# Score tiles in ten units, the maxima's rows issued ahead of a subtraction, and the places of routing in two parts

**Profiler page.** The page is one execution under the profiler, slowest core; times in us unless marked ns, Lnnn a source line. Parts: engine busy times, 40 slices in busy tenths (PEclk is TensorE's granted clock), DMA queues, the critical chain, the costliest instruction groups (busy, mean ns, idle before and its releaser), DMA issues.

```text
span 2126.3 us, 43124 instructions
## 1 busy us (share of the span) xinstructions
PE 1842.9 (87%) x13796; PEld 1185.5 (56%) x13796; DVE 1527.3 (72%) x4803; ACT 907.5 (43%) x1958; POOL 719.2 (34%) x1043
## 2 busy tenths in 40 slices
PE   4426999999999999998999999899999889998775
PEld 2313565555555555555556555555655577776554
DVE  6887788787887788787787878778786133333777
ACT  2202454444444444444444444444444434443333
POOL 2201223222332232233222223322223445554776
PEclk8756999999999999999999999999999999999999
DMA  9947898889888889888888898889886465666887
GB/s 308 348 124 193 223 249 237 224 240 248 246 241 232 242 225 251 238 241 238 232 228 243 240 249 235 232 232 247 238 233 183 123 184 175 188 181 155 247 257 218
DMA packets 504287, 482.05 MB, mean 227 GB/s; under 512 B 42146, under 2 KB 473586, under 8 KB 504066
## 3 DMA queue, kind: packets, MB, share of 16 engines
q1 hardware_dynamic: 447938, 408.02, 68.4%
q0 software_dynamic: 28448, 44.76, 8.4%
q10 hardware_dynamic: 27680, 26.52, 3.9%
HBM read 278.64 MB, written 199.89 MB: 225 GB/s over the span
## 4 chain that ended last, share of the span: by engine, by line
PE 53%; DVE 16%; DMA 11%; issue 11%; POOL 6%; SPq 1%; ACT 1%; POOLq 0%; DVEq 0%; ACTq 0%
PE bank L787 10%; PE bank L759 8%; PE bank L813 8%; PE bank L963 6%; DMA kept<-mrow 5%; PE bank L763 4%; DVE dump L1396 4%; POOL arena L715 3%; PE bank L974 3%; PE bank L845 3%; PE bank L762 3%; DVE columns L1417 3%; PE bank L836 3%; DMA arena<-expert_out,idx 2%; DVE bias_sb L1408 2%
## 5 line engine op out<-in xcount | busy, mean ns | idle before, releaser
L1125 ACT ACTIVATE kept<-bank 128x512 f32<-128x512 f32 x1024 | 607.2, 597 | 782.5 <-PE bank L763 770.1
L1396 DVE CUSTOM_DVE_ANT_1 dump<-bank,arena 128x512 bf16<-128x512 f32 x1024 | 664.3, 687 | 230.1 <-PE bank L787 173.6
L787 PE MATMUL bank<-kept 96*128 96x128 bf16 (+4 forms) x3072 | 371.0, 263 | 5.3 <-DVE mwin L1396 5.3
L759 PE MATMUL bank<-ident,arena 128*128 128x128 f32 x1536 | 353.5, 284 | 1.2 <-ACT kept L1125 0.9
L1408 DVE SCALAR_TENSOR_TENSOR bias_sb<-tri,bank 128x129 f32<-128x129 f32 x1024 | 286.1, 347 | 67.5 <-PE bank L802 66.2
L604 POOL TENSOR_TENSOR parts<-columns,parts 128x512 bf16<-128x512 f32 x96 | 111.6, 1163 | 611.1 <-DVE parts L1419 610.8
L759 PEld LDWEIGHTS bank<-ident,arena 128*128 128x128 f32 x1536 | 193.2, 142 | 206.5 <-ACT kept L1125 115.1
L787 PEld LDWEIGHTS bank<-kept 96*128 96x128 bf16 (+1 forms) x3072 | 196.9, 102 | 171.3 <-issue 112.8
L762 PE MATMUL bank<-kept 98*128 98x64 bf16 (+3 forms) x1024 | 282.0, 275 | 0.0
L763 PE MATMUL bank<-kept 98*128 98x448 bf16 (+3 forms) x1024 | 281.4, 275 | 0.0
L813 PE MATMUL bank<-kept,vals 128*17 128x512 f32 x2048 | 277.3, 614 | 0.7 <-ACT kept L1125 0.7
(11 more groups left out here) (146 smaller groups left out, 2536.4 us busy)
## 6 DMA issues: line engine op xcount, KB each, us to landing
arena<-bias_rows SPq DMA_DIRECT2D x128, 768.0 KB, 9.1
kept<-qk_parts SPq DMA_DIRECT2D x192, 384.0 KB, 7.6
bias_rows<-bias_sb SPq DMA_DIRECT2D x128, 516.0 KB
qk_parts<-parts SPq DMA_DIRECT2D x96, 384.0 KB
qk_parts<-parts SPq DMA_DIRECT2D x96, 256.0 KB
expert_out<-arena SPq DMA_DIRECT2D x144, 128.0 KB
arena<-bias_rows SPq DMA_DIRECT2D x256, 64.0 KB, 8.8
qk_parts<-parts SPq DMA_DIRECT2D x96, 128.0 KB
```

Source lines behind the costliest of these rows:

```text
L759: pe.matmul(bank[:, c0:c0 + P], rows, one, is_transpose=True, start=i == 0, stop=True, skip_group_check=i > 0)
L787: mm = pe.matmul(bank[to, c0:c0 + m], q[:, h, rows], k[:, X, h, j0:j0 + m], start=True, stop=True)
L1125: a.activation(probs[:, J % 2, h], ST[un % 2][:, :], ACT.Exp).then_inc(S("exp_done"), 1)
L1396: v.tensor_tensor_reduce(dump[:, un % 2].rearrange("p (a c) -> p a c", a=2), FB[un % 3][:, :].rearrange("p (a c) -> p a c", a=2), near_and ...
```

**Timings so far.**

- time, median of 3 runs: 2121.7 us (2121.54 to 2127.74)
- the profiled execution: 2127.99 us, its span 2126.3 us
- busy share of the span: TensorE, VectorE, ScalarE, GpSimd: 87%, 72%, 43%, 34%
- 150 to 1480 us: span, TensorE busy, VectorE busy, granted clock, DMA share: 1330.00 us, 1226.19 us, 1054.93 us, 0.97, 0.86
- 1000 to 1063 us: granted clock: 0.92
- 1063 to 1125 us: granted clock: 1.00
- one maximum of a score tile (L1396): 687 ns, 1024 times
- one subtraction of low parts on GpSimd (L604): 1163 ns, 96 times

**Task.**

```python
xn = layernorm(x)                                    # x: 16 x 512 x 256
q, k, v = split(xn @ in_proj_weight.T + in_proj_bias)  # 16 heads of 16
scores = (q / 4) @ k.T                               # 512 x 512 per head
bias = take_along_axis((q / 4) @ rel_pe.T, clip(j - i, -64, 64) + 64)
s = (softmax(scores + bias) @ v) @ out_w.T + out_b
top2 = top_k(sigmoid(xn @ gate_w + gate_b), 2)       # 16 experts
f = xn + shared_mlp(xn) + sum(weight * expert_mlp(xn) for the two)
x = x + s * silu(f)
```

**Patch.** The sixteen score tiles of a pass go into units 0 to 9, and the split and the transposition of the maxima into units 9 and 10. GpSimd issues the maxima's four DMAs ahead of the second item's subtraction, where it did so ahead of the third's, and ahead of all stores of the attention output, where it did so between two pairs. `place` is cut into `ranks_in_order`, which stays after the first shortened pass with the clearing of two of four windows, and `places`, which comes after the third with the clearing of the other two. SyncE and GpSimd wait for the routing where they first need it.

```diff
-        S_AT = spread([2, 1, 2, 1, 2, 1, 2, 1, 2, 1, 1], 0)
-        MAX_AT, TURN_MAX_AT = 10, 11
+        S_AT = spread([2, 1, 2, 1, 2, 2, 1, 2, 1, 2], 0)
+        MAX_AT, TURN_MAX_AT = 9, 10
...
                 if s.rb:
                     q = (s.qd + 2) % NQ
+                    if s.G == 0:
+                        sp.wait_ge(S("routed"), 1)
...
-            def tables_used():
-                sp.wait_ge(S("routed"), 1)
-
-            bodies(sp, emit, {1: rows_stored, 3: tables_used})
+            bodies(sp, emit, {1: rows_stored})
...
                     for c in range(3):
-                        if c == 2 and s.p1:
+                        if c == 1 and s.p1:
                             store_maxima(s)
                         split_low(s, c)
                 if not s.last:
                     spread_rows(s)
-                if s.oproj:
-                    store_attention(s, (2, 3))
                 if s.p1 and not s.proj:
                     store_maxima(s)
                 if s.oproj:
-                    store_attention(s, (4, 5))
+                    store_attention(s, (2, 3, 4, 5))
...
+                if s.b == 0 and s.qd == 2:
+                    scatter_ready()
...
-            bodies(pool, emit, {3: scatter_ready})
+            bodies(pool, emit)
...
-            def finish_route():
-                place()
+            def clear_windows(quads):
+                first = HI - QH
+                for q in quads:
+                    v.memset(win[0:CLIP, q, first:HI, P:EPITCH], 0.0)
+                    ins = v.memset(win[CLIP:P, q, first:HI, 0:P], 0.0)
+                return ins
+
+            def start_route():
+                ranks_in_order()
                 dve.wait_ge(S("tri_done"), 1)
                 for u in range(2):
                     dve.wait_ge(S(f"xn_out{u}"), 16 * NB // 2)
                     dve.wait_ge(S(f"xT_out{u}"), 16 * NB // 2)
-                first = HI - QH
-                for q in range(NQ):
-                    v.memset(win[0:CLIP, q, first:HI, P:EPITCH], 0.0)
-                    v.memset(win[CLIP:P, q, first:HI, 0:P], 0.0)
-                ins = v.memset(arena[:, FAR_ZEROS:FAR_ZEROS + EPITCH], 0.0)
-                ins.then_inc(S("routed"), 1)
+                clear_windows(range(2))
+                link(v.memset(arena[:, FAR_ZEROS:FAR_ZEROS + EPITCH], 0.0))
+
+            def finish_route():
+
+                places()
+                clear_windows(range(2, NQ)).then_inc(S("routed"), 1)
                 dve.wait_ge(S("routed"), 1)
...
-            def place():
+            def ranks_in_order():
...
                 link(ins)
+
+            def places():
+                shift = P.bit_length() - 1
                 for k, oh in ((0, oh1), (1, oh2)):
                     link(v.tensor_tensor(oh, oh, g1, ALU.mult))
...
-            bodies(dve, emit, {1: finish_route})
+            bodies(dve, emit, {1: start_route, 3: finish_route})
```

More of the change, by code:

```diff
@@ L679, in gather_rows, with scatter_ready @@
                                      bass.IndirectOffsetOnAxis(ap=order[:, n:n + 1], axis=0)).then_inc(S(f"xs_in{u}"), 16)
+            def scatter_ready():
+                pool.wait_ge(S("routed"), 1)
+                pool.wait_ge(S("order_zeroed"), 16)
+                for u in range(2):
+                    pool.wait_ge(S(f"xn_out{u}"), 16 * NB // 2)
             def spread_rows(s):
```

**Predicted.** TensorE was taken to set the pace in the attention passes. From 2121.7 us, less 20 (waits), 12 (clock) and 8 (start), plus 10 (VectorE), came about 2092 us, range 2068 to 2112 us.

**Outcome.** Change in run time: +1.4%.

The changed kernel takes 2157.03 us (median of 4 runs, 2146.49 to 2160.7) against 2124.66 us (2121.54 to 2127.74); the ratio is 1.0136, 95% interval 1.0107 to 1.0166. The profiled execution took 2160.7 us, its span 2158.9 us.

What follows compares the result with a forecast made beforehand.

Steps and rivals of the forecast that it cites:

- the subtraction of 1.16 us as taken out of the maxima's chain: GpSimd in passes with projections: a subtraction of 1.16 us leaves the chain ahead of the maxima's rows.
- strongest way to a slower time: Attention passes: TensorE waits 0.69 us for VectorE in 62 passes, 43 us, giving 2145 us; slower by over 0.3%: chance 0.06.
- the forecast gain of 30 us: Whole kernel: 2121.7 us less 20, 12 and 8 us, plus 10 us, to about 2092 us.
- The chain of the maxima starts earlier: Attention passes: the chain from the maxima to their rows starts one unit, some 1.3 us, earlier.
- the 10 us that the prediction took back for VectorE: Units 4 and 5: four maxima beside the normalisation mostly fit VectorE's waits; 10 us charged as a loss.
- The stops at the heads of passes: TensorE's first transposed score tile waits for the maxima's rows, 32.1 us in all; about 20 us was to go.
- The 12 us that the clock was to give back: After stops at the heads of passes the granted clock falls, costing some 25 us; 12 us was to return.
- The start: Ahead of the first full pass: places and half the clearing leave TensorE's path; of about 16 us, 8 is kept.

**Why the prediction was wrong.**

**The main cause.** The change moves GpSimd's second subtraction of low parts (1.16 us) behind the four issues of the maxima's rows, and there it runs at the time at which VectorE splits the third item. While the two overlap, VectorE's cast does not get on: 29 casts took 1.18 us in place of 0.42 us, 21.9 us in all, and the split of the third item, 1.62 us before, took 2.34 us in the mean of the 29 passes from 250 us on. Behind it wait the bias tiles, and TensorE for them at the end of the pass: 40.4 us in all from 200 to 1480 us, against 21.4 us where the subtraction was held until that split was over. With it so held, and the rest of the change as it is, the kernel took 2129.0 us, a ratio of 1.0005 to the kernel before, where the changed kernel has 1.0136. With the maxima's rows issued ahead of the third subtraction again, as before, and the rest of the change kept, it was 1.0052.

**The step that failed first.** The prediction counted the subtraction of 1.16 us as taken out of the maxima's chain, and so as a gain, and didn't ask where it would go: it put the price of its new place at nothing, and the runs show some 28 us (2157.0 us, and 2129.0 us with the subtraction held). GpSimd is 34% busy, but what it does lies beside VectorE's work, and moving it changed which of VectorE's operations it meets. Nor did the prediction's strongest way to a slower time name this: it charged 43 us for TensorE's waits for VectorE's maxima. Waits of that size are there (39.8 us ahead of the transposition), but the denser units, which bring them, save nearly as much elsewhere and cost 0.3% when made alone. With the subtraction held the kernel is still no faster than before; why the forecast gain of 30 us did not come either is told below.

**The chain of the maxima starts earlier: mostly wrong.** The prediction had it start one unit, 1.3 us, earlier. In a pass without projections of queries and keys and without the output's, VectorE ended the split of the maxima at the same point as before. The timelines of ScalarE and VectorE show the first exponential of that pass and the last operation of the split, first before and then after the change:

```profile
1193.78 0.60 ACT L1125 ACTIVATE kept<-bank 128x512 f32<-128x512 f32 x1 [0.51 <-PE bank L763]
...
1206.55 0.17 DVE L1484 TENSOR_TENSOR mparts<-mwin,mhigh 128x16 f32<-128x16 f32 x1
```

```profile
1218.76 0.60 ACT L1124 ACTIVATE kept<-bank 128x512 f32<-128x512 f32 x1 [0.23 <-PE bank L762]
...
1231.58 0.17 DVE L1494 TENSOR_TENSOR mparts<-mwin,mhigh 128x16 f32<-128x16 f32 x1
```

From the exponential's start to the start of the split's last operation it is 12.77 us before and 12.82 us after. VectorE is idle for only 1.3 of these 13 us in either kernel (the median of such passes), so denser tiles find it busy. Its pace is not all that holds the point there: with each maximum over half the columns, 0.42 us in place of 0.69 us, the median was 12.98 us. In the passes with projections the medians are 15.8 to 15.9 us before and 15.8 us after; only in those with the output projection did the point come earlier, 13.69 us in place of 15.22 us. What did come earlier in the pass shown is the transposition, because TensorE now stops for it instead of doing other work first; TensorE's timeline in the same pass, before and after:

```profile
1207.64 0.27 PE L929 MATMUL bank<-ident,mparts 128*32 128x128 f32 x1
```

```profile
1231.80 0.28 PE L928 MATMUL bank<-ident,mparts 128*32 128x128 f32 x1 [0.97 <-DVE mparts L1494]
```

Before the change the transposition (L929) starts 1.09 us after the start of the split's last operation, and in the changed kernel (L928) 0.22 us after it, with TensorE idle for 0.97 us. Over the passes this wait comes to 39.8 us, four times the 10 us that the prediction took back for VectorE.

**The stops at the heads of passes: right, the gain behind them not.** Where the first transposed score tile waits for the maxima's rows, TensorE was to wait about 20 of 32.1 us less; the wait shrank to 3.1 us. But the denser units, taken alone, give a ratio of 1.0032: the new stop ahead of the transposition costs what the old stop at the head did. The 12 us that the clock was to give back did not come either: from 250 to 1600 us the granted clock is 0.99 before and after the change. With the denser units alone, and with the whole change but the subtraction held back, it is 1.00, and neither kernel was faster than the one before (ratios 1.0032 and 1.0005).

**The start: mis-sized.** Moving the places of routing behind the third shortened pass was to save 8 us of the 16 us that it takes off the path to TensorE's first tile. ScalarE's first exponential comes at 174.5 us in place of 191.6 us, 17.2 us earlier, but the first full pass takes 35.5 us in place of 23.4 us, since the maxima on VectorE wait behind the places until 183.7 us. The third full pass begins at 233.9 us in the kernel with the denser units alone, and with the places in two parts at 230.6 us in the changed kernel, at 232.2 us in that without the new order in the projecting passes, and at 233.4 us in that with the subtraction held back: the places in two parts are worth 0.5 to 3.3 us there.

**Which operations are held up.** In the trace of the changed kernel VectorE's maxima, which read a bank, average 689 ns where a subtraction on GpSimd runs beside them and 687 ns where none does; for bias tiles it is 347 and 349 ns. The cast, from buffer to buffer, takes 1178 and 421 ns, and in the changed kernel with the old units put back VectorE's subtraction of two buffers went from 693 to 1889 ns, in the mean of the eight that met GpSimd's. Not all that reads a buffer is held up: in the kernel before, a reduction of one buffer (L1317) took 406 to 413 ns in four meetings and 420 ns at most elsewhere. The Trainium skill says this of the hardware in "Advanced Engine Details and Errata", section "VectorE Performance Modes": VectorE's second port to the buffers is shared with GpSimd, so that GpSimd's instructions and VectorE's in a two-port mode block each other. The trace agrees for VectorE's cast, 1178 against 421 ns; in which mode the cast ran it does not show. The Trainium skill's page "SBUF — State Buffer", section "Terms", says that the one that loses the shared pair of ports is blocked fully for the other's whole instruction; the trace bears that out in all 29 meetings, where the cast ended 0.29 us after GpSimd's subtraction did.

**What to carry to other kernels.**

Before an operation of GpSimd is moved, look at which of VectorE's operations will run at its new time; here a cast from buffer to buffer took nearly three times as long (1178 against 421 ns), and so did a subtraction of two buffers, while those that read a bank ran beside it unharmed. Putting a producer's tiles closer together brings its consumer's end no nearer if the consumer is busy nearly throughout; an engine that works in order then only stops earlier, and loses the work that it did in the meantime. A stop that vanishes from a list of waits isn't a gain until the same list shows that no other stop has taken its place.

**What the runs showed that was not expected.**

The trace of the kernel before already held four such meetings, ahead of the attention passes. An operation of VectorE's on two buffers of the routing, 0.42 us by itself, took 0.82 to 1.15 us when GpSimd's subtraction was running:

```profile
L1319 DVE TENSOR_TENSOR arena<-arena x8: 424/622/1153, 60.6 to 124.9; 128x256 f32<-128x256 f32 x8
```

What decides which of the two engines has to wait is not settled. GpSimd's subtraction took 1.15 to 1.27 us in the kernel before and in the changed one alike. At the two longest of the kernel before, 1.27 us, GpSimd had been idle for 4.9 and 9.6 us, and an operation of VectorE's on two buffers had begun 0.16 us earlier; that operation took its usual 0.42 us. With the old units put back in the changed kernel it went the other way: one subtraction of VectorE's began 0.26 us ahead of GpSimd's, which it met, and still took 1.98 us in place of 0.69, so a start ahead of GpSimd's subtraction did not protect it. But there GpSimd had been issuing DMAs until 0.01 us before its subtraction, and the trace does not show whether they had a part in it.

The changed kernel with the old units put back, or with the transposition one unit later, is slower still (ratios 1.0293 and 1.0202) than as it is (1.0136), though only 27 and 8 of VectorE's operations were stretched. Longer waits of TensorE at the heads and ends of passes and a lower granted clock, 0.96 and 0.97 from 250 to 1600 us where the changed kernel has 0.99, go with it; how much of the loss each of these is stays open.
